# A decoder layer on eight cores: causal mask and subtractions moved to GpSimd, both tail tiles side by side

## The chip, the cores and the metric

The kernel runs as one program on the 8 cores of one Trainium2 chip. Two cores share one of the four items, each takes half of its rows, and no core talks to another. The time is the device time of the slowest core, in microseconds (us), and lower is better. Engines: PE is TensorE, DVE is VectorE, ACT is ScalarE, POOL is GpSimd, SP is SyncE.

## The reference, cut to what matters

```python
# x: (4, 512, 128): 4 items of 512 rows, 128 columns; 16 heads of 8 columns; 8 experts
R_hat = (1 + exp(v)) / (1 + exp(v - w * |i - j|))          # gate by distance
scores = relu(q @ k.T) * R_hat, masked above the diagonal
x = x + softmax(scores / sqrt(8)) @ v @ Wo + bo             # q, k, v of layernorm(x)
x = x + xattn(layernorm(x), context)                        # 77 context rows, one head
f = layernorm(x); a = (f * ln_scale + ln_bias) @ attn_w.T + attn_b + f   # twice-normed f
h = gelu(a @ w1[e] + b1[e]); e_out = h @ w2[e] + b2[e]      # expert by position of the tile
x = x + gelu(e_out @ next_w.T + next_b)
```

## The kernel before, in words

Each core owns two tiles of 128 query rows, A (earlier) and B (later), of one batch item. Heads go in groups of four (R = 4, G = 4), so there are 8 **units**. Units 0 to 3 are A's: two 128-wide key blocks, one shared slot (X) and A's own, the diagonal one. Units 4 to 7 are B's: three key blocks, the last one diagonal. The shared slot X serves A on one kind of core and B on the other; per-head factors merge it in later.

One unit goes through these steps. PE makes the scores of four heads in PSUM banks 0 to 3 (`scores`, L1029 and L1034). DVE multiplies them by the gate and takes the row maximum (`gates`, L716 and L728, a fused instruction that reads PSUM and one SBUF operand), into `zbuf`. DVE then takes relu and subtracts the maximum (`shifts`: L760, two 128x512 instructions with two SBUF operands, in units 0 to 3; L765, four of 128x384, in units 4 to 7). PE transposes `zbuf` into banks 4 and 5 in turn (`turn_unit`, L1053) and adds a matrix of -1e30 above the diagonal by one bf16 matmul (L1057; L1071 in the last unit). ACT takes the exponential into `probT` (`prob`, L513). PE multiplies with the values (`values`, L1114 and L1120), ACT copies the sums (`o_copy`, L528), PE turns them back (`turn_context`), ACT saves them (`ctx_save`).

The order on each engine is written out by hand and nothing is reordered. PE's loop over u is: `scores(u+1)`, `values(u-1)`, `turn_unit(u, ...)`, `turn_context(u-1)`, and a small product for the cross-attention. `scores(u+1)` overwrites banks 0 to 3 and so waits until all gates of unit u are done. ACT's loop is `o_copy(u-1)`, then (in unit 3) `x_tops`, which scales the maxima that the gates of unit 4 need (L503), then the exponentials. The last unit (7) goes head by head (`last_gate`, `last_shift`, `turn_last`, `last_prob`, `first_values`, `last_values`, `turn_first`).

POOL has little: constants, the gate's diagonal mask (`mask_gate`, L332), the head masks of q (`mask_q`, L340), the residual plus bias (L354), a scaled weight (L355), the factors of A's merge (`merge_ax`, L364 to L367), A's merged context (`stage("context")`, L378 and L390), and the powers of -0.5 of the norms in the tail (L396 for one column, L400 for two).

The tail takes each tile through: `context_sum`, `context_turn`, `context_copy`, `attn_out`, `attn_stats`, `attn_rstd`, `xscore`, `xmax`, `xprob`, `xprob_turn`, `xprob_copy`, `xout`, `xout_add`, `xout_bn`, `xout_stats`, `xout_rstd`, `fnorm` and `flat`, `fnorm_turn`, `fnorm_copy`, `xattn`, `xattn_copy`, `up` (L1187), `hidden` (gelu, L567), `next` (L1204), `act`, `y`. A dictionary, `A_AT`, hangs A's first stages into units 5 and 6, so A runs ahead: its `attn_out` and `xscore` stand in unit 6 on PE, and its up and next products stand before B's. Between them PE folds w2 with next_w (`w2n_products`, L1009).

SP issues all loads at the start and the two stores at the end. The change leaves SP's queue as it is.

## Time and profile before

| what | us |
|---|---|
| median of 3 runs (62.08 to 62.39) | 62.1 |
| the profiled execution's own time | 62.61 |
| its span on core 0, the slowest | 60.6 |
| spans of cores 0 to 7 | 60.6, 59.7, 60.2, 59.1, 60.2, 59.0, 60.3, 59.1 |
| busy: PE, DVE, ACT, POOL | 51.7, 40.5, 36.5, 17.1 |

The granted TensorE clock was 1.000 on all eight cores. Busy times are sums over the span; which engine sets the pace differs by stage, so the chain of waits and the timelines of single engines are what to read. A matmul in float32 shows as two entries (x2), a transpose as one.

### The profile page before, as it was taken

How to read it: one execution, taken by the hardware profiler on the slowest of the kernel's cores; microseconds unless marked ns; L12 is line 12 of the kernel's file. 1: busy time of each engine (PE TensorE's matmuls, PEld its weight loads, DVE VectorE, ACT ScalarE, POOL GpSimd, SP SyncE). 2: the span in 40 equal slices, each digit the busy share in tenths (PEclk: the TensorE clock that was granted, in tenths of full speed). 3: DMA queues.
4: the chain of work that ended last, by engine and by line, in shares of the span. 5: the costliest groups of instructions: out<-in, count | busy, mean ns of one | idle time of the engine just before them, and what ended most of it. 6: DMA issues, size and time to landing. Idle time of an engine off the chain costs nothing.

```text
span 60.6 us, 1513 instructions; the slowest of 8 cores (59.0 to 60.6 us)
## 1 busy us (share of the span) xinstructions
PE 51.7 (85%) x527; PEld 40.7 (67%) x527; DVE 40.5 (67%) x183; ACT 36.5 (60%) x97; POOL 17.1 (28%) x40
## 2 busy tenths in 40 slices
PE   0899798959999997693999999999999798996920
PEld 0899595949978781562655648788589647995910
DVE  0047915599999995089999999994837846544010
ACT  0813999899999382381283663766941676731710
POOL 5807522399267028200010800023000800300000
PEclk9999999999999999999999999999999999999999
DMA  0696601568795599787995000000000000000101
GB/s 0 179 209 164 226 1 36 22 126 92 134 141 53 92 283 263 121 119 128 258 370 235 19 0 11 0 0 0 0 0 0 0 5 0 11 0 0 43 0 43
DMA packets 6347, 5.13 MB, mean 85 GB/s; under 512 B 450, under 2 KB 5954, under 8 KB 6340
## 3 DMA queue, kind: packets, MB, share of 16 engines
q1 hardware_dynamic: 6052, 4.83, 37.3%
q10 hardware_dynamic: 288, 0.21, 1.1%
q8 instruction: 4, 0.07, 0.5%
q14 instruction: 3, 0.02, 0.1%
...
## 4 chain that ended last, share of the span: by engine, by line
PE 65%; DVE 12%; DMA 7%; issue 5%; ACT 4%; POOL 1%; ACTq 1%; DVEq 0%
PE bank L1053 11%; DMA small<-in_small 7%; PE bank L1034 6%; PE bank L1029 5%; PE bank L1114 4%; PE bank L1120 4%; DVE zbuf L728 4%; PE bank L1204 4%; PE bank L1187 3%; DVE zbuf L716 3%; PE bank L1069 3%; PE bank L936 3%; PE bank L1009 2%; PE bank L1057 2%; ACT probT L513 2%
## 5 line engine op out<-in xcount | busy, mean ns | idle before, releaser
L513 ACT ACTIVATE probT<-bank 128x512 f32<-128x512 f32 x17 | 9.9, 594 | 2.0 <-PE bank L1057 1.0
L1053 PE MATMUL bank<-ident,zbuf 128*128 128x128 f32 x68 | 9.5, 279 | 0.3
L936 PE MATMUL bank<-ident 128*128 128x128 f32 x36 | 7.7, 376 | 1.7 <-POOL ident L295 1.7
L1053 PEld LDWEIGHTS bank<-ident,zbuf 128*128 128x128 f32 x68 | 7.4, 141 | 2.1 <-issue 1.1
L728 DVE CUSTOM_DVE_ANT_0 zbuf<-bank,gate,m_xb 128x384 f32<-128x384 f32 x12 | 6.7, 613 | 2.3 <-ACT m_xb L503 2.3
L936 PEld LDWEIGHTS bank<-ident 128*128 128x128 f32 x36 | 6.9, 283 | 1.8 <-POOL ident L295 1.7
L528 ACT COPY o_sb<-bank 128x256 f32<-128x256 f32 (+1 forms) x7 | 2.3, 325 | 7.7 <-PE bank L1114 5.3
L716 DVE CUSTOM_DVE_ANT_0 zbuf<-bank,gate 128x128 f32<-128x128 f32 x28 | 6.2, 283 | 0.7 <-PE bank L1029 0.7
L430 ACT ACTIVATE gate<-range_ax,neg_v,small 128x256 f32<-128x256 f32 x12 | 6.3, 597 | 0.0
L760 DVE SCALAR_TENSOR_TENSOR zbuf<-zbuf,m_ax 128x512 f32<-128x512 f32 x8 | 5.2, 692 | 0.1
...
L1034 PE MATMUL bank<-kT,q_m 32*128 32x384 f32 x32 | 3.7, 533 | 1.0 <-DVE m_b L728 1.0
L765 DVE TENSOR_SCALAR zbuf<-zbuf,m_b 128x384 f32<-128x384 f32 x12 | 4.2, 415 | 0.1
L400 POOL TENSOR_TENSOR t_rstd<-t_rstd,mhalf 128x2 f32<-128x2 f32 x2 | 1.4, 700 | 9.2 <-DVE t_rstd L800 9.2
L1029 PE MATMUL bank<-kT,q_m 32*128 32x128 f32 x64 | 2.9, 294 | 0.8 <-DVE m_ax L716 0.7
L1114 PE MATMUL bank<-probT,v_all 128*9 128x128 f32 x64 | 2.7, 274 | 0.9 <-issue 0.9
L567 ACT ACTIVATE hid<-bank,side 128x128 f32<-128x128 f32 x8 | 2.3, 368 | 1.7 <-PE bank L1187 1.7
L340 POOL TENSOR_SCALAR q_m<-q_all,mask_c 128x384 f32<-128x384 f32 x3 | 2.7, 905 | 2.0 <-ACT q_all L453 2.0
L1029 PEld LDWEIGHTS bank<-kT,q_m 32*128 32x128 f32 x64 | 2.2, 185 | 1.5 <-issue 1.3
L1114 PEld LDWEIGHTS bank<-probT,v_all 128*9 128x9 f32 x64 | 1.3, 89 | 2.6 <-issue 2.3
L657 DVE BATCH_NORM_STATS2 stats<-res 128x6 f32<-128x128 f32 x4 | 0.9, 276 | 2.9 <-DMA res<-in_rows 2.9
L1187 PE MATMUL bank<-xat,w 128*128 128x128 f32 x16 | 2.2, 279 | 0.6 <-issue 0.6
...
## 6 DMA issues: line engine op xcount, KB each, us to landing
...
```

Of the source, the lines that this page charges most:

```text
L430: nc.scalar.activation(gate[:, u, r, 0:2 * P], range_ax[:, :], ACT.Sigmoid, bias=neg_v[:, g:g + 1], scale=small[:, SM_W + g:SM_W + g + 1]) ...
L513: nc.scalar.activation(probT[:, u % 2, k * 512:(k + 1) * 512], bank_of_turn(n), ACT.Exp).then_inc(exped, 1)
L716: last = dve.tensor_tensor_reduce(zbuf[:, u % ZBUFS, z:z + P], bank[:, r, k * P:(k + 1) * P], weight[:, ::-1], 1.0, 0.0, ALU.mult, ALU.max ...
L728: last = dve.tensor_tensor_reduce(zbuf[:, u % ZBUFS, r * 3 * P:(r + 1) * 3 * P], bank[:, r, 0:3 * P], gate[:, i, r, P:4 * P][:, ::-1], 1.0 ...
L760: dve.scalar_tensor_tensor(out=z, in0=z, scalar=0.0, in1=top, op0=ALU.max, op1=ALU.subtract).then_inc(shifted, 1)
L765: dve.tensor_scalar(z, z, 0.0, m_b[:, r, u - G:u - G + 1], ALU.max, ALU.subtract).then_inc(shifted, 1)
L936: mm(bank[:, b, 0:P], ident[:, :], ident[:, :], start=True, stop=True)
L1029: last = mm(bank[:, r, k * P:(k + 1) * P], q_m[rows_of[r], i, k * P:(k + 1) * P], kT[rows_of[r], k * P:(k + 1) * P], start=True, stop=True)
L1034: last = mm(bank[:, r, 0:3 * P], q_m[rows_of[r], i, 2 * P:3 * P], kT[rows_of[r], P:4 * P], start=True, stop=True)
L1053: last = mm(bank_of_turn(n)[:, r * P:(r + 1) * P], zbuf[:, u % ZBUFS, at:at + P], ident[:, :], start=(r == 0), stop=(r == R - 1 and not di ...
L1114: last = mm(bank[32 * r:32 * r + VW, O_BANK, k * P:(k + 1) * P], v_all[:, slot, G * r + i, :], probT[:, u % 2, k * 512 + r * P:k * 512 + ( ...
L1187: mm(bank[:, UP_BANK[t][c], 0:P], w1[:, t * FF + c * P:t * FF + (c + 1) * P], xat[:, t, :], start=True, stop=True).then_inc(done["up"][t], 1)
```

## The change

- **Mask.** The bf16 mask matmuls go, except in heads 2 and 3 of the last unit. In their place POOL clears `probT` above the diagonal after the exponential: `mask_prob(u)`, one 128x512 select for each of units 0 to 6, and `mask_last_prob(r)`, 128x128, for heads 0 and 1 of unit 7. `values` waits for it (`prob_masked`) before the diagonal block.
- **Subtractions.** POOL takes the X half of units 2 and 3 (`shift_x`, four 128x128 instructions) and three heads of four of units 4 to 7 (`shift_head`, 128x384). DVE keeps the rest. The gates of units 4 to 6 now signal head by head.
- **POOL's order.** After `mask_gate(2)`: `mask_prob(0)`, `shift_x(2)`, `mask_gate(3)`, `mask_prob(1)`, the two residual sums, `shift_x(3)`, `mask_prob(2)`, `merge_ax`; then for u = 4 to 7: three `shift_head(u, r)`, then `mask_prob(u-1)`; after that `merge_b` and the last two masks.
- **ACT.** `x_tops` moves ahead of `o_copy(2)`.
- **A's merge** (`stage("context")`) goes from POOL to DVE, three instructions behind unit 5's shift.
- **Tail.** A's `attn_out` and `xscore` move from unit 6 to behind `turn_first`; every later stage runs for A and then for B. `xout_rstd` is split into four one-column powers. The bias of out_b is added by DVE and not by PE.

```diff
+    POOL_AX = (2, 3)
+    POOL_HEADS = 3
+    def vector_shifts(u):
+        return sum(2 - (v in POOL_AX) if is_ax(v) else R - POOL_HEADS for v in range(u))
+    def pool_shifts(u):
+        return sum(int(v in POOL_AX) if is_ax(v) else POOL_HEADS for v in range(u))
+    MASKED_LATE = 2
...
-        A_AT = {"context": (5, "early"), "context_sum": (6, "mid"), "context_turn": (6, "early"),
-                "context_copy": (6, "early"), "attn_out": (6, "end"), "xscore": (6, "end")}
+        A_AT = {"context": (5, "late"), "context_sum": (6, "mid"), "context_turn": (6, "early"),
+                "context_copy": (6, "early")}
...
-        UP_BANK = ((1, 2, 0, TAIL_BANK), (1, 2, TAIL_BANK, 4))
+        UP_BANK = (1, 2, 4, TAIL_BANK)
...
+            def shift_x(u):
+                pool.wait_ge(x_gated, POOL_AX.index(u) + 1)
+                for r in range(R):
+                    z = zbuf[:, u % ZBUFS, r * P:(r + 1) * P]
+                    last = pool.tensor_scalar(z, z, 0.0, m_ax[:, 0, r, u:u + 1], ALU.max, ALU.subtract)
+                last.then_inc(pool_shifted, 1)
+            def shift_head(u, r):
+                if u == LAST:
+                    pool.wait_ge(last_gated, r + 1)
+                else:
+                    pool.wait_ge(head_gated, R * (u - G) + r + 1)
+                z = zbuf[:, u % ZBUFS, r * 3 * P:(r + 1) * 3 * P]
+                pool.tensor_scalar(z, z, 0.0, m_b[:, r, u - G:u - G + 1], ALU.max, ALU.subtract
+                                   ).then_inc(pool_shifted, 1)
+            def mask_prob(u):
+                k = turns_of(u) - 1
+                pool.wait_ge(exped, first_turn(u) + k + 1)
+                own = probT[:, u % 2, k * 512:(k + 1) * 512].rearrange("p (r n) -> p r n", n=P)
+                pool.affine_select(out=own, in_=own, compare_op=ALU.is_ge, fill=0.0, base=0,
+                                   pattern=[[0, R], [1, P]], channel_multiplier=-1).then_inc(prob_masked, 1)
...
             mask_gate(2)
+            mask_prob(0)
+            shift_x(2)
             mask_gate(3)
+            mask_prob(1)
             pool.wait_ge(ld_side, 16)
             pool.wait_ge(ld_context, 16)
             for t in range(2):
                 pool.tensor_tensor(res_bo[:, t, :], res[:, OWN[t], :], mat["bo"], ALU.add).then_inc(biased, 1)
-            pool.tensor_scalar(awT_s[:, :], mat["awT"], col["ln_scale"], 1.0, ALU.mult, ALU.mult
-                               ).then_inc(aw_scaled, 1)
+            shift_x(3)
+            mask_prob(2)
...
+            def xout_rstd(t, which):
+                pool.wait_ge(done["xout_stats"][t], 2 - which)
+                pool.tensor_tensor(t_rstd[:, t, 1, which:which + 1], t_rstd[:, t, 1, which:which + 1], mhalf[:, 0:1],
+                                   ALU.pow).then_inc(done["xout_rstd"][t], 1)
             merge_ax()
-            stage("context", 0)
+            for u in range(G, UNITS):
+                for r in range(POOL_HEADS):
+                    shift_head(u, r)
+                mask_prob(u - 1)
+                if u == G:
+                    pool.tensor_scalar(awT_s[:, :], mat["awT"], col["ln_scale"], 1.0, ALU.mult, ALU.mult
+                                       ).then_inc(aw_scaled, 1)
             merge_b()
+            for r in range(MASKED_LATE):
+                mask_last_prob(r)
             stage("attn_rstd", 0)
-            stage("xout_rstd", 0)
             stage("attn_rstd", 1)
-            stage("xout_rstd", 1)
+            xout_rstd(0, 1)
+            xout_rstd(0, 0)
+            xout_rstd(1, 1)
+            xout_rstd(1, 0)
...
             for u in range(LAST):
+                if u == G - 1:
+                    x_tops()
                 if u >= 1:
                     o_copy(u - 1)
                 for name in a_tail(u, "early"):
                     stage(name, 0)
-                if u == G - 1:
-                    x_tops()
                 prob(u, 0)
                 if u == 0:
                     v_copy()
@@ -617,7 +659,6 @@
                     wo_key_copy()
                 if u == 3:
                     xval_copy()
-            stage("res1_copy", 0)
             last_prob(0)
             o_copy(LAST - 1)
             last_prob(1)
@@ -625,20 +666,21 @@
             factors("b")
             last_prob(2)
             last_prob(3)
-            stage("xprob", 0)
             last_o_copy()
-            stage("xprob_copy", 0)
             stage("context_copy", 1)
-            w2n_copy(0)
+            stage("res1_copy", 0)
             stage("res1_copy", 1)
             attn_c_copy()
+            stage("xprob", 0)
+            stage("xprob", 1)
+            w2n_copy(0)
+            load_table(ACT.Gelu)
+            w2n_copy(1)
             stage("fnorm_copy", 0)
-            stage("xprob", 1)
-            load_table(ACT.Gelu)
+            stage("fnorm_copy", 1)
             stage("hidden", 0)
-            w2n_copy(1)
+            stage("hidden", 1)
             stage("act", 0)
-            stage("hidden", 1)
             stage("act", 1)
...
+                if name == "context":
+                    dve.wait_ge(factor_ax, 1)
+                    dve.wait_ge(ctx_saved, G)
+                    whole = "p r g w -> p (r g) w"
+                    by_x, by_a = (factor[:, k, :].rearrange("p (h o) -> p h o", o=1).to_broadcast([P, H, VW])
+                                  for k in range(2))
+                    dve.tensor_tensor(part_a[:, :, :, :].rearrange(whole), ctx_ax[:, 1, :, :, :].rearrange(whole), by_a,
+                                      ALU.mult)
+                    link(dve.scalar_tensor_tensor(
+                        out=part_x[:, 0, :, :, :].rearrange(whole), in0=ctx_ax[:, 0, :, :, :].rearrange(whole),
+                        scalar=flag_a, in1=by_x, op0=ALU.mult, op1=ALU.mult))
+                    dve.tensor_tensor(ctx_all[:, 0, :, :, :].rearrange("p r g w -> p (r g w)"),
+                                      part_a[:, :, :, :].rearrange("p r g w -> p (r g w)"),
+                                      part_x[:, 0, :, :, :].rearrange("p r g w -> p (r g w)"), ALU.add
+                                      ).then_inc(done[name][t], 1)
...
+                    for r in range(POOL_HEADS, R):
                         shifts(u, r)
-            last_gate(0)
-            last_gate(1)
-            last_shift(0)
-            last_gate(2)
-            last_shift(1)
-            last_gate(3)
-            last_shift(2)
-            last_shift(3)
-            stage("attn_stats", 0)
-            stage("xmax", 0)
+                for name in a_tail(u, "late"):
+                    stage(name, 0)
+            for r in range(R):
+                last_gate(r)
+            last_shift(R - 1)
             early_context()
             stage("context_sum", 1)
+            stage("attn_stats", 0)
+            stage("attn_stats", 1)
+            stage("xmax", 0)
+            stage("xmax", 1)
+            dve.wait_ge(ld_row, 16)
+            dve.wait_ge(out_b_psum, 1)
+            dve.tensor_tensor(out_b[:, :], bank[0:2, 2, 0:D], next_b, ALU.add).then_inc(out_b_ready, 1)
             stage("xrec", 0)
+            stage("xprob_copy", 0)
+            stage("xrec", 1)
+            stage("xprob_copy", 1)
             stage("xout_add", 0)
             stage("xout_bn", 0)
+            stage("xout_add", 1)
             stage("xout_stats", 0)
-            stage("attn_stats", 1)
+            stage("xout_bn", 1)
+            stage("xout_stats", 1)
             stage("fnorm", 0)
             stage("flat", 0)
-            stage("xmax", 1)
-            stage("xattn_copy", 0)
-            stage("xrec", 1)
-            stage("xprob_copy", 1)
-            dve.wait_ge(out_b_psum, 1)
-            dve.tensor_copy(out_b[:, :], bank[0:2, 2, 0:D]).then_inc(out_b_ready, 1)
-            stage("xout_add", 1)
-            stage("xout_bn", 1)
-            stage("xout_stats", 1)
             stage("fnorm", 1)
             stage("flat", 1)
-            stage("fnorm_copy", 1)
+            stage("xattn_copy", 0)
+            stage("xattn_copy", 1)
             stage("y", 0)
-            stage("xattn_copy", 1)
             stage("y", 1)
...
             def turn_unit(u, k):
                 n = first_turn(u) + k
                 if n >= 2:
@@ -1043,39 +1103,40 @@
                     pe.wait_ge(k_copied, 2)
                 if n == 1:
                     pe.wait_ge(normT_dve, 1)
-                diagonal = k == turns_of(u) - 1
-                if is_ax(u):
-                    pe.wait_ge(shifted, shifts_before(u) + k + 1)
+                if u in POOL_AX and k == 0:
+                    pe.wait_ge(pool_shifted, pool_shifts(u) + 1)
+                elif is_ax(u):
+                    pe.wait_ge(shifted, vector_shifts(u) + (1 if u in POOL_AX else k + 1))
                 for r in range(R):
                     if not is_ax(u) and k == 0:
-                        pe.wait_ge(shifted, shifts_before(u) + r + 1)
+                        await_head(u, r)
                     at = k * 512 + r * P if is_ax(u) else r * 3 * P + k * P
                     last = mm(bank_of_turn(n)[:, r * P:(r + 1) * P], zbuf[:, u % ZBUFS, at:at + P], ident[:, :],
-                              start=(r == 0), stop=(r == R - 1 and not diagonal), is_transpose=True)
-                if diagonal:
-                    pe.wait_ge(causal_ready, 2)
-                    last = mm(bank_of_turn(n).rearrange("p (r n) -> p r n", n=P), ident_b[:, :],
-                              causal_b[:, :].rearrange("p (o n) -> p o n", o=1).to_broadcast([P, R, P]),
-                              start=False, stop=True)
+                              start=(r == 0), stop=(r == R - 1), is_transpose=True)
                 last.then_inc(turned, 1)
...
                     for k, slot in enumerate((SLOT_X, SLOT_A)):
+                        if k == 1:
+                            pe.wait_ge(prob_masked, u + 1)
                         for r in range(R):
...
                     if t == 0 and c == 1:
                         pe.wait_ge(out_b_ready, 1)
-                    if t == 1 and c < FC - 1:
-                        pe.wait_ge(done["hidden"][0], (1, 2, FC)[c])
-                    mm(bank[:, UP_BANK[t][c], 0:P], w1[:, t * FF + c * P:t * FF + (c + 1) * P], xat[:, t, :],
+                    if t == 0 and c == 2:
+                        pe.wait_ge(done["fnorm_copy"][1], 1)
+                    if t == 1:
+                        pe.wait_ge(done["hidden"][0], c + 1)
+                    mm(bank[:, UP_BANK[c], 0:P], w1[:, t * FF + c * P:t * FF + (c + 1) * P], xat[:, t, :],
                        start=True, stop=True).then_inc(done["up"][t], 1)
...
             turn_first()
-            stage("xprob_turn", 0)
+            stage("attn_out", 0)
+            stage("xscore", 0)
+            stage("context_turn", 1)
             w2n_products(0, (0, 1))
-            stage("xout", 0)
-            stage("context_turn", 1)
-            w2n_products(0, (2,))
             stage("attn_out", 1)
-            w2n_products(0, (3,))
             stage("xscore", 1)
             attn_c_product()
-            keep_warm(3, 1)
+            w2n_products(0, (2, 3))
+            out_b_product()
+            stage("xprob_turn", 0)
+            stage("xout", 0)
+            stage("xprob_turn", 1)
+            next_bias(0)
+            stage("xout", 1)
+            next_bias(1)
+            w2n_products(1, (0, 1, 2, 3))
+            pe.wait_ge(w2n_done, 1)
+            keep_warm(1, 2)
             stage("fnorm_turn", 0)
-            out_b_product()
             stage("xattn", 0)
-            out_b_bias()
-            stage("xprob_turn", 1)
-            keep_warm(3, 1)
-            stage("xout", 1)
-            up(0, (0, 1, 2, 3))
-            w2n_products(1, (0, 1, 2, 3))
-            next_bias(0)
-            next_bias(1)
+            stage("fnorm_turn", 1)
+            up(0, (0, 1))
+            stage("xattn", 1)
+            up(0, (2, 3))
+            up(1, (0, 1))
             next_product(0, (0, 1))
-            stage("fnorm_turn", 1)
-            next_product(0, (2, 3))
-            stage("xattn", 1)
-            up(1, (0, 1, 2, 3))
+            up(1, (2,))
+            next_product(0, (2,))
+            up(1, (3,))
+            next_product(0, (3,))
             next_product(1, (0, 1, 2, 3))
```

## Rows read from the trace of the kernel before

**Rows 1.** The page, parts 1 and 2: busy time by engine, granted TensorE clock

```profile
PE 51.7 (85%) x527; PEld 40.7 (67%) x527; DVE 40.5 (67%) x183; ACT 36.5 (60%) x97; POOL 17.1 (28%) x40
...
PEclk9999999999999999999999999999999999999999
```

**Rows 2.** The chain that ended last, in order of time: start us, us, what

```profile
19.56 0.66 PE bank L1029 x16
...
22.63 0.86 PE bank L1034 x8
...
23.83 0.92 issue
...
28.22 0.93 PE bank L1034 x8
...
32.74 0.78 PE bank L1120 x24
...
35.66 0.86 PE bank L1034 x8
...
39.55 0.22 PE bank L1148 x2
...
40.40 0.33 PE bank L1069 x3
...
44.84 0.13 PE bank L1098
...
51.22 0.89 PE bank L1187 x8
...
55.84 1.13 PE bank L1187 x8
56.97 1.07 PE bank L1204 x8
...
58.37 0.29 DVE y_out L881
```

**Rows 3.** Timeline of ACT: start us, us, line; in brackets idle before, releaser

```profile
16.44 0.58 ACT L513 ACTIVATE probT<-bank 128x512 f32<-128x512 f32 x1
...
25.21 0.37 ACT L528 COPY o_sb<-bank 128x256 f32<-128x256 f32 x1 [2.05 <-PE bank L1114]
25.48 0.31 ACT L503 ACTIVATE m_xb<-m_ax,small 128x16 f32<-128x16 f32 x1
```

**Rows 4.** Timeline of DVE: unit 4, and the tail

```profile
25.92 0.62 DVE L728 CUSTOM_DVE_ANT_0 zbuf<-bank,gate,m_xb 128x384 f32<-128x384 f32 x1 [2.34 <-ACT m_xb L503]
...
28.20 1.41 DVE L765 TENSOR_SCALAR zbuf<-zbuf,m_b 128x384 f32<-128x384 f32 x4
...
55.40 0.34 DVE L877 TENSOR_SCALAR xat<-bank,attn_c 128x128 f32<-128x128 f32 x1
```

**Rows 5.** DVE's line L760: duration ns min/median/max, first and last start us

```profile
L760 DVE SCALAR_TENSOR_TENSOR zbuf<-zbuf,m_ax x8: 677/688/737, 13.2 to 22.9; 128x512 f32<-128x512 f32 x8
```

**Rows 6.** POOL's line L340: duration ns min/median/max, first and last start us

```profile
L340 POOL TENSOR_SCALAR q_m<-q_all,mask_c x3: 588/591/1537, 11.5 to 13.4; 128x384 f32<-128x384 f32 x3
```

**Rows 7.** Timeline of PE on core 3: the values of unit 2

```profile
22.96 0.62 PE L1114 MATMUL bank<-probT,v_all 128*9 128x128 f32 x16
```

**Rows 8.** Timeline of POOL

```profile
12.19 0.64 POOL L332 TENSOR_SCALAR_AFFINE_SELECT gate<-gate 128x512 f32<-128x512 f32 x1
...
18.88 0.37 POOL L355 TENSOR_SCALAR awT_s<-side 128x128 f32<-128x128 f32 x1
22.36 1.30 POOL L364 TENSOR_SCALAR below_m<-m_ax,small 128x16 f32<-128x16 f32 x1 [3.11 <-DVE m_ax L716]
...
24.05 0.30 POOL L366 TENSOR_SCALAR below<-below_m 128x16 f32<-128x16 f32 x1
...
41.51 0.58 POOL L396 TENSOR_TENSOR t_rstd<-t_rstd,mhalf 128x1 f32<-128x1 f32 x1 [1.13 <-DVE t_rstd L800]
47.19 0.70 POOL L400 TENSOR_TENSOR t_rstd<-t_rstd,mhalf 128x2 f32<-128x2 f32 x1 [5.10 <-DVE t_rstd L800]
```

99 lines of the change are left out of this document (46 added, 53 removed).

## The prediction

> **What bounds the kernel now.** I read the page first. PE is busy 51.7 us of 60.6, no other engine is near it, and the clock is granted in full in every slice [rows 1]. But a busy PE is a mean over stages, so I went on to the chain that ended last, in order of time [rows 2]. Three stretches are to be seen in it.
>
> In A's units the chain lies on PE: the scores of unit 3 start at 19.56 and those of unit 4 at 22.63, 3.07 us a unit. Then something else takes over. PE stands still for 0.92 at 23.83, in the middle of the values of unit 2, with no wait of the program behind it ("issue"). On core 3 the same 16 matmuls run through in 0.62 [rows 7], and core 3's span is 1.5 us shorter. ACT's copy of those sums therefore starts at 25.21 only, the scaled maxima follow at 25.48 [rows 3], and DVE, idle for 2.34, starts unit 4's gates at 25.92 [rows 4]. The scores of unit 5 wait for these gates until 28.22 [rows 2].
>
> In B's units a round takes 3.72: 28.22 to 35.66 is two of them [rows 2]. DVE is full there (four gates and four subtractions of 1.41 in all, the next gate at once [rows 4]), and PE nearly so. Unit 6 also carries A's output and scores, from 39.55 to 40.40.
>
> The tail starts where the last transposed sums are ready, at 44.84 + 0.13 = 44.97 [rows 2], call it T0, and ends with B's y at 58.37 + 0.29 = 58.66, so it takes 13.7. B alone is late there; A's products are done before.
>
> **The change up to T0.** The sum is for core 0.
>
> *ACT's new order.* The scaled maxima no longer wait for the sums of unit 2. Unit 4's gates then start as soon as its scores are there. Those were ready at 22.63 + 0.86 = 23.49 [rows 2], so up to 2.4 us are to be had if PE keeps its time.
>
> *PE's masks.* One 128x512 bf16 matmul, about 0.22, goes from each of units 0 to 6.
>
> *POOL's prices.* A 128x512 select takes 0.64, a 128x128 scaling 0.37 [rows 8], a 128x384 scaling 0.59 as the shortest and median of three [rows 6]. The subtraction has other operations than these; I take the same times, 0.37 and 0.59. Below that nothing speaks for it; the upper end is the mean of L340's three, 0.91, since the third took 1.54.
>
> *The blocking.* That third one started at 13.4, beside two of DVE's L760, the first of which began at 13.2 [rows 5, 6]. The 16-column scaling at 22.36, beside the last L760 (started 22.9, ended near 23.6), took 1.30, where the next of its size took 0.30 [rows 8]. So a POOL instruction stands still until an L760 beside it is nearly over. The other way round little is seen: the longest L760 took 737 ns against 688 [rows 5], while POOL was busy with a 0.59 instruction until 13.4. I take 0.05 for a DVE instruction that meets POOL's.
>
> The Trainium skill (SBUF — State Buffer, "SBUF: two separate sides") says that the port pair shared by DVE and GpSimd is an exclusive lock for a whole instruction, and that the later one of the two waits in full. The trace agrees for POOL, not for DVE. By the rule, DVE's three merge instructions (two SBUF operands each) could wait up to 0.64 for unit 4's mask, unit 6's gates would end that much later, and my time would be some 0.3 higher.
>
> *A's units on POOL.* Unit 0's second exponential ends at 16.44 + 0.58 = 17.02 [rows 3]. DVE's L760 pairs begin 3.03 apart, from 13.2 to 22.3 [rows 5], so unit 1's holds POOL until about 17.4, so the mask is done at 18.05. PE wants it at about 17.4 and waits 0.7. Then come `shift_x(2)` (4 x 0.37, part of it under an L760, done near 20.2), `mask_gate(3)` 0.64, `mask_prob(1)` 0.64: done at 21.5, and PE, later by now, waits 0.55. Against these 1.25 stand two masks of 0.22 that are gone, so the scores of unit 4 start at about 23.5, 0.85 later than before. Unit 4's gates run from 24.4 to 26.6, 1.5 earlier than before, and are no longer what the scores of unit 5 wait for. That is PE itself: scores 0.86, half the values, the mask of unit 2 (ready at 24.9, behind `shift_x(3)`) or the 0.92 standstill, whichever is longer, the rest of the values, eight transposes, and the small products: 27.55 instead of 28.22. **Gain 0.67.** If the standstill falls behind the mask instead of beside it, 0.6 of this is lost; if it goes as on core 3, 0.6 more is gained.
>
> *B's units.* DVE's round becomes four gates and one subtraction, 2.2 + 0.35, and the loop from gates to scores to gates is some 3.1. PE's is longer: 3.72 less 0.22 for the mask is 3.5. POOL's is 3 x 0.59 + 0.64 = 2.4, but it is late by order: `mask_prob(u-1)` stands behind three heads of unit u, and the values of unit u-1 are PE's next after the scores. Head 2 is ready on POOL about 2.4 after unit u's gates begin, the mask at 3.0; PE has the scores and two thirds of the values behind it at about 3.7. So mostly hidden, and if not, each 0.1 costs 0.1. I count 0.3 in all, for unit 4, where DVE's three merge instructions hold POOL for about 0.4. Three rounds give 3 x 0.22, A's output and scores leave unit 6 (40.40 - 39.55 = 0.85 [rows 2]), and 0.3 goes: **gain 1.2.**
>
> *The last unit.* The three heads of unit 7 fit under the transposes of unit 6. But `mask_prob(6)` can only start when unit 6's third exponential ends, 0.6 after its transposes, and takes 0.64; PE has 0.33 of transposes [rows 2] and two thirds of 0.78 of values before it needs it. It waits 0.5. The masks of heads 0 and 1 are short and hidden. **Loss 0.45.**
>
> T0 comes 0.67 + 1.2 - 0.45 = 1.4 earlier.
>
> **The tail.** Before, B's xat is ready at 55.40 + 0.34 = 55.74 [rows 4], T0 + 10.8, and the end is 2.9 later: up 1.13, next 1.07 [rows 2], act and y. Two terms change. First, xat. B's score softmax no longer stands behind A's cross products on PE (-0.3, my estimate); B's norm power is the third of four of 0.58 in place of one of 0.70 right behind its statistics [rows 8] (+0.15); on PE the first half of A's up (0.89 for four chunks [rows 2]) stands ahead of B's xattn (+0.45). Together +0.3. Second, the finish. From B's xat on PE still has B's four up and four next products and A's four next products between them, at 0.22 each a chunk of two, 2.7, and then act and y, 0.6: 3.4 instead of 2.9, +0.5. **Loss 0.8**, from 0 (A's products fit into gaps) to 1.5 (half of B's stages each 0.1 later behind A's). A's earlier stages are hidden behind B's and cost nothing more; the gelu table load is off the path, since it runs while DVE and POOL make the norms.
>
> **The sum.** 1.4 - 0.8 = 0.6 less. Against the profiled execution's 62.61 that is 62.0; the median of the runs is 0.5 below that execution, and I put the change against it: 62.1 - 0.6 = **61.5 us**.
>
> **Rivals.**
> - *The masks hide.* The PE waits of 0.7, 0.55 and 0.5 would be smaller if POOL meets DVE less often; then PE loses only its own work. For it: POOL is idle for 43 us of the span [rows 1]. Against: the order is fixed and the times above leave no slack. About 1.1 less: 60.4.
> - *The tail pays for both tiles.* A no longer runs ahead, and each stage of B stands behind A's on an engine. Every stage is in order on its engine, which speaks for it; that most of B's stages alternate between engines speaks against it. Loss 1.4 in place of 0.8: 62.1, no change.
> - *POOL is late in every unit (slower).* Three heads at 0.75, midway between 0.59 and 0.91, make each mask 0.48 later. Some 0.4 of it reaches PE in each of the three rounds of B's units, and 0.4 in A's: 1.6 more, 63.1. It decides from 0.6 us of added waiting on `prob_masked`, over all units, on. For it stands the 1.54 of L340 [rows 6]; against it, that L760 runs only four times beside POOL's new work and L765 no longer four times a unit.
> - *The gates block POOL too.* The Trainium skill (Perfetto Trace Analysis, "Optimizing Scalar/DVE Operations") warns that moving work between the two might not help, since they share a port. As a mechanism here: if gates and POOL's instructions took turns, a round of B would be 2.2 + 0.35 + 2.4 = 5.0 against 3.7, four times, with A's work gone some 4 us slower, 66. Against it: the select at 12.19 ran in 0.64 right beside unit 0's gates [rows 8].
>
> **How the numbers follow.** My case 0.40, its own range 60.9 to 61.8; masks hide 0.20; tail 0.17; POOL late 0.20; gates block 0.03. Faster by over 0.5% (0.31 us, about what a measurement of this kernel can tell) is the first two, 0.60; within it the third, 0.17; slower the last two, 0.23. The range reaches from 60.3 to 63.0: it leaves out a part of the first rival, half of "POOL late" and the last.
>
> **What would show it.** Right: unit 4's gates start near 24.4 with no wait for m_xb; the scores of unit 5 near 27.5; rounds near 3.5; T0 near 43.5; PE waits on POOL's probT in units 0, 1 and 6; POOL's 128x384 at 0.59; the tail at 14.5. Wrong: rounds of 3.7 and more, waits for POOL in every unit, a POOL subtraction far from 0.59, a T0 that comes 1.4 earlier with a tail that gives back more than 1, or a standstill of PE at another place.

## The result and the profile after

The changed kernel takes 77.61 us (median of 4 runs, 77.36 to 78.25); the kernel before takes 62.25 beside it (4 runs, 62.08 to 63.08). The ratio is 1.251, with a 95% interval of 1.232 to 1.270. The profiled execution took 77.36, its span is 75.6 on core 7, and the eight cores' spans lie between 70.8 and 75.6. The forecast was 61.5 with a range of 60.3 to 63.0, so it was wrong, and in sign as well. Some executions of a kernel are more than 1.5% slower than its best, or have one die's cores behind at a lower granted clock: the times below are medians over all executions, the ratios leave such ones out and are given where enough remained.

The page of the kernel after, core 7: busy times, the granted clock in 40 slices, the chain's shares by engine, and the two groups of POOL's subtractions.

```profile
PE 59.9 (79%) x516; PEld 46.4 (61%) x516; DVE 38.4 (51%) x172; ACT 37.1 (49%) x97; POOL 45.1 (60%) x67
...
PEclk9999999999996599985558999569999955555799
...
PE 37%; POOL 35%; DVE 13%; DMA 6%; issue 4%; ACT 1%; ACTq 1%; DVEq 0%
...
L371 POOL TENSOR_SCALAR zbuf<-zbuf,m_b 128x384 f32<-128x384 f32 x12 | 18.8, 1579 | 0.6 <-DVE m_b L772 0.6
...
L361 POOL TENSOR_SCALAR zbuf<-zbuf,m_ax 128x128 f32<-128x128 f32 x8 | 6.6, 830 | 0.5 <-DVE m_ax L758 0.5
```

Against [rows 1], two things have come in. POOL holds 35% of the chain, and one of its subtractions takes 1579 ns per 128x384 and 830 per 128x128, where the forecast had 0.59 and 0.37. And the clock is no longer granted in full: slices of 1.89 us with a 5 stand at 34 to 40 us, near 25 and 48, and in a row from 60.5 to 70. A 5 means that TensorE had some half of its clock, the lower level of 1.2 GHz instead of 2.4, for most of that slice.

POOL's timeline shows what the first of these does (start, length, instruction, and in brackets idle time before it).

```profile
18.31 3.34 POOL L361 TENSOR_SCALAR zbuf<-zbuf,m_ax 128x128 f32<-128x128 f32 x4 [0.46 <-DVE m_ax L758]
21.61 0.63 POOL L345 TENSOR_SCALAR_AFFINE_SELECT gate<-gate_near 128x512 f32<-128x512 f32 x1
22.19 0.63 POOL L379 TENSOR_SCALAR_AFFINE_SELECT probT<-probT 128x512 f32<-128x512 f32 x1
...
23.65 3.22 POOL L361 TENSOR_SCALAR zbuf<-zbuf,m_ax 128x128 f32<-128x128 f32 x4
...
28.61 4.76 POOL L371 TENSOR_SCALAR zbuf<-zbuf,m_b 128x384 f32<-128x384 f32 x3
33.33 0.64 POOL L379 TENSOR_SCALAR_AFFINE_SELECT probT<-probT 128x512 f32<-128x512 f32 x1
...
34.40 4.74 POOL L371 TENSOR_SCALAR zbuf<-zbuf,m_b 128x384 f32<-128x384 f32 x3
39.10 0.63 POOL L379 TENSOR_SCALAR_AFFINE_SELECT probT<-probT 128x512 f32<-128x512 f32 x1
...
45.59 4.66 POOL L371 TENSOR_SCALAR zbuf<-zbuf,m_b 128x384 f32<-128x384 f32 x3
50.20 0.63 POOL L379 TENSOR_SCALAR_AFFINE_SELECT probT<-probT 128x512 f32<-128x512 f32 x1
```

From 18.31 to 50.83 POOL is hardly ever idle. A round of B needs 3 x 1.57 + 0.63 = 5.3 there, where PE's needs some 3.6, and the mask behind POOL's subtractions is what PE waits for. L1177 is `values` in A's units, L1185 in B's; the longest wait, 2.8, is for unit 3's mask, which stands behind unit 4's three heads:

```profile
PE bank L1177 <- POOL probT L379: 5.4, 3, 2.8
PE bank L1185 <- POOL probT L379: 2.5, 2, 1.8
```

(Of core 7: microseconds waited in all, times, and the longest.) Behind two of these waits PE also works at the lower clock: its eight transposes take 1.97 at 23.21 and at 34.58, and 1.10 at 27.85. The last transposed sums, T0 of the prediction, are ready at 54.79, not at 44.97:

```profile
54.51 0.28 PE L1159 MATMUL bank<-ident,o_sb 96*128 96x96 f32 x1
```

B's y ends 18.84 later, at 73.34 + 0.29 = 73.63, where the tail before took 13.68. So the 15.0 us that core 7's span has over the 60.6 of before are 9.8 up to T0 and 5.2 in the tail. The windows view of the kernel after gives the tail of two cores (length; busy time and instructions of PE, its loads, DVE, ACT and POOL; granted clock; DMA share; GB/s). Core 7:

```profile
54.80:73.60 18.80, 16.69 (x93) 14.44 (x92) 8.20 (x36) 8.33 (x24) 3.24 (x6) 0.73 0.00 1
```

and core 2, whose last sums were ready at 53.99:

```profile
54.00:68.80 14.80, 12.57 (x93) 10.63 (x92) 8.18 (x36) 7.96 (x24) 3.24 (x6) 1.00 0.00 2
```

The same 93 matmuls: 14.8 us at full clock, 18.8 at a mean of 0.73. DVE, ACT and POOL do the same work in nearly the same busy time. So of the 5.2 lost in core 7's tail, 1.2 is the new order and 4.0 the clock.

### The profile page after: what moved, and what is told of

It reads as the page before. It is cut to its first block, busy times and chain, and to the rows that moved or that the text cites. A ratio compares the mean times of both kernels' runs of the same rounds, so it can differ in the third digit from the quotient of the medians.

```text
span 75.6 us, 1514 instructions; the slowest of 8 cores (70.8 to 75.6 us)
## 1 busy us (share of the span) xinstructions
PE 59.9 (79%) x516; PEld 46.4 (61%) x516; DVE 38.4 (51%) x172; ACT 37.1 (49%) x97; POOL 45.1 (60%) x67
## 4 chain that ended last, share of the span: by engine, by line
PE 37%; POOL 35%; DVE 13%; DMA 6%; issue 4%; ACT 1%; ACTq 1%; DVEq 0%
POOL zbuf L371 19%; POOL zbuf L361 8%; DMA small<-in_small 6%; DVE zbuf L758 5%; PE bank L1254 4%; POOL probT L379 4%; PE bank L1114 4%; PE bank L1060 3%; PE bank L1271 3%; PE bank L1087 2%; DVE zbuf L803 2%; PE bank L1126 2%; PE bank L991 2%; PE bank L1234 2%; PE bank L1264 2%
## 5 line engine op out<-in xcount | busy, mean ns | idle before, releaser
L371 POOL TENSOR_SCALAR zbuf<-zbuf,m_b 128x384 f32<-128x384 f32 x12 | 18.8, 1579 | 0.6 <-DVE m_b L772 0.6
L1114 PE MATMUL bank<-ident,zbuf 128*128 128x128 f32 x68 | 12.2, 332 | 0.1
L1114 PEld LDWEIGHTS bank<-ident,zbuf 128*128 128x128 f32 x68 | 9.5, 170 | 2.0 <-issue 1.3
L1177 PE MATMUL bank<-probT,v_all 128*9 128x128 f32 x64 | 3.3, 291 | 5.4 <-POOL probT L379 5.4
L361 POOL TENSOR_SCALAR zbuf<-zbuf,m_ax 128x128 f32<-128x128 f32 x8 | 6.6, 830 | 0.5 <-DVE m_ax L758 0.5
L1185 PE MATMUL bank<-probT,v_all 128*9 128x128 f32 x72 | 3.7, 335 | 2.5 <-POOL probT L379 2.5
L379 POOL TENSOR_SCALAR_AFFINE_SELECT probT<-probT 128x512 f32<-128x512 f32 x7 | 4.8, 681 | 1.6 <-ACT probT L558 1.6
L1177 PEld LDWEIGHTS bank<-probT,v_all 128*9 128x9 f32 x64 | 1.0, 89 | 7.7 <-POOL probT L379 6.2
L1185 PEld LDWEIGHTS bank<-probT,v_all 128*9 128x9 f32 x72 | 1.8, 105 | 5.5 <-issue 5.2
L803 DVE SCALAR_TENSOR_TENSOR zbuf<-zbuf,m_ax 128x512 f32<-128x512 f32 x6 | 4.3, 743 | 0.1
L434 POOL TENSOR_TENSOR t_rstd<-t_rstd,mhalf 128x1 f32<-128x1 f32 x4 | 2.1, 548 | 3.4 <-DVE t_rstd L843 3.4
L1254 PE MATMUL bank<-xat,w 128*128 128x128 f32 x16 | 3.9, 393 | 0.3 <-issue 0.3
```

The costliest lines, as they stand in the source:

```text
L361: last = pool.tensor_scalar(z, z, 0.0, m_ax[:, 0, r, u:u + 1], ALU.max, ALU.subtract)
L371: pool.tensor_scalar(z, z, 0.0, m_b[:, r, u - G:u - G + 1], ALU.max, ALU.subtract).then_inc(pool_shifted, 1)
L379: pool.affine_select(out=own, in_=own, compare_op=ALU.is_ge, fill=0.0, base=0, pattern=[[0, R], [1, P]], channel_multiplier=-1).then_inc(p ...
L803: dve.scalar_tensor_tensor(out=z, in0=z, scalar=0.0, in1=top, op0=ALU.max, op1=ALU.subtract).then_inc(shifted, 1)
L1114: last = mm(bank_of_turn(n)[:, r * P:(r + 1) * P], zbuf[:, u % ZBUFS, at:at + P], ident[:, :], start=(r == 0), stop=(r == R - 1), is_trans ...
L1254: mm(bank[:, UP_BANK[c], 0:P], w1[:, t * FF + c * P:t * FF + (c + 1) * P], xat[:, t, :], start=True, stop=True).then_inc(done["up"][t], 1)
```

## Experiments

Two theories stood after this. **Price:** POOL's queue is full because `max, subtract` costs it 1.57 and not 0.59. **Clock:** the side-by-side tail loses its time to a granted clock that falls. Times in this section stand beside runs of the kernel before on the same chip (a median of 62.1 to 63.3, by chip). T0 and the tail are read from PE's and DVE's timelines, core by core, as above. The kernels ran on different chips, and a core's first gate starts anywhere between 10.4 and 13.1, by when its inputs are ready. So where two runs' T0 are compared closely, it is counted from the core's own first gate (unit 0, 128x128, on DVE).

### What POOL's instruction costs

**f1_forms** appends to the kernel before, after everything else has ended, 15 instructions on POOL:

```diff
+            pool.wait_ge(done["y"][1], 1)
+            link(pool.memset(form[:, :, :], 0.5))
...
+                pool.tensor_scalar(f[k], f[14], top, 1.0, ALU.mult, ALU.mult)
...
+                pool.tensor_scalar(f[k], f[k], 0.0, top, ALU.max, ALU.subtract)
+            pool.tensor_scalar(f[8], f[8], 1.0, top, ALU.mult, ALU.subtract)
+            pool.tensor_scalar(f[9], f[9], 0.0, top, ALU.max, ALU.mult)
+            pool.tensor_scalar(f[10], f[10], top, None, ALU.subtract)
+            pool.tensor_scalar(f[11], f[11], 0.0, None, ALU.max)
+            pool.tensor_scalar(f[12], f[12], top, 0.0, ALU.subtract, ALU.add)
+            pool.tensor_tensor(f[13], f[13], f[15], ALU.subtract)
```

> The kernel before with 15 extra instructions on GpSimd, 128x384 each, after everything else has ended, so nothing else runs beside them. If the pair of operations sets the price, max with subtract takes about 1.6 us in place or not, and mult with mult about 0.59 in place or not; the single forms say which of the two operations is the dear one. If working in place is what costs, mult with mult in place takes 1.6 too. If it was DVE beside it, all take about 0.6 here. The span grows by some 14 us for that reason alone.

POOL's timeline of f1_forms; no other engine works in this stretch:

```profile
63.48 1.14 POOL L415 TENSOR_SCALAR form<-form,m_b 128x384 f32<-128x384 f32 x2
64.60 1.14 POOL L417 TENSOR_SCALAR form<-form,m_b 128x384 f32<-128x384 f32 x2
65.73 3.12 POOL L419 TENSOR_SCALAR form<-form,m_b 128x384 f32<-128x384 f32 x2
68.84 3.10 POOL L421 TENSOR_SCALAR form<-form,m_b 128x384 f32<-128x384 f32 x2
71.93 1.57 POOL L422 TENSOR_SCALAR form<-form,m_b 128x384 f32<-128x384 f32 x1
73.49 1.57 POOL L423 TENSOR_SCALAR form<-form,m_b 128x384 f32<-128x384 f32 x1
75.05 1.24 POOL L424 TENSOR_SCALAR form<-form,m_b 128x384 f32<-128x384 f32 x1
76.27 1.16 POOL L425 TENSOR_SCALAR form<-form 128x384 f32<-128x384 f32 x1
77.42 1.58 POOL L426 TENSOR_SCALAR form<-form,m_b 128x384 f32<-128x384 f32 x1
78.98 0.99 POOL L427 TENSOR_TENSOR form<-form 128x384 f32<-128x384 f32 x1
```

A pair `mult, mult` costs 0.57, into another tile (L415) or in place (L417). `max, subtract` costs 1.56, again either way (L419, L421). `mult, subtract`, `max, mult` and `subtract, add` cost the same 1.57; one operation alone costs 1.24 (subtract) or 1.16 (max). It is the operations that set the price, not the writing in place, not the port, and not a neighbour, since DVE stood still. The kernel before has only `mult, mult` of this shape on POOL. The one execution of f1_forms took 81.96; that is the price of what is appended, some 20 us, and says nothing more.

**e1_mult** is the changed kernel with the cheap pair in the same places. It leaves the subtraction out (the shifted scores are zero wherever POOL makes them), so only its time is of use.

```diff
-                    last = pool.tensor_scalar(z, z, 0.0, m_ax[:, 0, r, u:u + 1], ALU.max, ALU.subtract)
+                    last = pool.tensor_scalar(z, z, m_ax[:, 0, r, u:u + 1], 0.0, ALU.mult, ALU.mult)
...
-                pool.tensor_scalar(z, z, 0.0, m_b[:, r, u - G:u - G + 1], ALU.max, ALU.subtract
+                pool.tensor_scalar(z, z, m_b[:, r, u - G:u - G + 1], 0.0, ALU.mult, ALU.mult
```

> The changed kernel, GpSimd's subtractions replaced by a multiplication by the same column and by 0.0 (so the shifted scores are zero where GpSimd makes them, and the softmax is flat there). Theory: the pair max, subtract is the price that I missed; then the 128x384 instruction takes 0.59, the clock stays full, and the time is my forecast's, 61.5 (60.9 to 61.8). Rival, contention of GpSimd with DVE's gates: the instruction stays at 1.5 and the time at 77. Rival, the tail or the order is at fault beside it: instruction 0.59 but time 63 to 66.

POOL's timeline on core 1:

```profile
32.36 1.71 POOL L371 TENSOR_SCALAR zbuf<-zbuf,m_b 128x384 f32<-128x384 f32 x3 [0.79 <-DVE m_b L772]
34.76 0.63 POOL L379 TENSOR_SCALAR_AFFINE_SELECT probT<-probT 128x512 f32<-128x512 f32 x1 [0.69 <-ACT probT L558]
```

Three heads take 1.71, POOL waits for its work again, and T0 is 43.13 to 43.46 on the eight cores instead of 53.99 to 56.38. The clock no longer falls before T0 either. So all that was lost up to T0 goes with the price; how much of it was POOL's queue and how much PE's lower clock between its waits, these runs don't divide. By the sum: 12 x (1.58 - 0.59) + 8 x (0.83 - 0.37) = 15.5 us more in POOL's queue. The forecast T0 of 43.5 and the measured 54.8 are 11.3 apart; the other 4 could fit into idle time that POOL would have had; this is a reading and not a measurement.

The time did not follow: 65.89 (65.02 to 66.09, 5 runs) against 62.12, where about 61.5 was expected; it is the last rival's, a cheap instruction and 63 to 66. The tails are 14.85 to 14.86 on five cores, 16.23 and 16.38 on two and 18.85 on core 7. What is left after the price is the tail, and the core with the longest one sets the time.

### Undoing the parts one by one

**e2_sub_back** takes all subtractions back to DVE and keeps the masks on POOL and the new tail:

```diff
-    POOL_AX = (2, 3)
-    POOL_HEADS = 3
+    POOL_AX = ()
+    POOL_HEADS = 0
...
-            shift_x(2)
...
-            shift_x(3)
```

> The changed kernel with all subtractions back on DVE; the masks stay on GpSimd, the maxima's scaling first on ScalarE, the tail side by side. Theory: most of the 15.4 us goes, the rest is a little under the kernel before: masks save up to 0.22 in each of 7 units, the tail loses 0.8: 61.5 to 62.5. Rival, masks on GpSimd are late by themselves: 64 or more, with PE waiting on probT.

It took 66.68 (64.66 to 67.05, 4 runs) against 62.12, above what was expected, and in the range of the rival "masks late". But PE waits for masks for 1.1 to 1.2 in all here, and T0 is 43.35 to 44.16, not later than before (43.4 to 45.0); the tail is 14.85 to 14.87 on three cores and 16.16 to 16.45 on five. So it says the same as e1_mult: past the price, the tail is what costs.

**e7_head1** and **e10_head2** put one head and two heads of each of B's units on POOL, and the rest on DVE, with all else as changed:

```diff
-    POOL_AX = (2, 3)
-    POOL_HEADS = 3
+    POOL_AX = ()
+    POOL_HEADS = 1
```

> The changed kernel with one head of four on GpSimd in units 4 to 7 and none of units 2 and 3. GpSimd then needs 1.58 + 0.64 = 2.2 us a unit where PE needs 3.6. Theory (GpSimd's sum per unit against PE's round decides): T0 within 0.3 of that with no head there (43.7), rounds about 3.6. Rival (any subtraction there delays, by its 1.58 in line ahead of the mask): T0 1 us later or more.

> The changed kernel with two heads of four on GpSimd in units 4 to 7 and none of units 2 and 3. GpSimd needs 2 x 1.58 + 0.64 = 3.8 us a unit against PE's 3.6. Theory: just over the edge, T0 0.3 to 1.5 later than with one head (43.4), far from the 54.8 of three heads. Rival, cost per instruction in line ahead of the mask rather than per unit: each head costs four times 1.58, T0 near 50.

With one head the time is 66.28 (66.02 to 67.01, 3 runs) against 63.21 and T0 is 43.07 to 43.82: one subtraction at 1.57 hides in POOL's idle time. With two, the one execution took 68.23 against 62.42 and T0 is 45.6 to 46.6, over two microseconds later, where 0.3 to 1.5 was expected. On core 1, whose clock never fell, it is 45.74. POOL's timeline on core 1 of e10_head2 shows why:

```profile
29.93 3.11 POOL L371 TENSOR_SCALAR zbuf<-zbuf,m_b 128x384 f32<-128x384 f32 x2
33.00 0.63 POOL L379 TENSOR_SCALAR_AFFINE_SELECT probT<-probT 128x512 f32<-128x512 f32 x1
33.77 3.29 POOL L371 TENSOR_SCALAR zbuf<-zbuf,m_b 128x384 f32<-128x384 f32 x2
37.02 0.63 POOL L379 TENSOR_SCALAR_AFFINE_SELECT probT<-probT 128x512 f32<-128x512 f32 x1
```

3.11 + 0.63 is 3.7 a round, or 4.0 from mask to mask here, beside PE's 3.6. The queue is full with two heads, and with three it is the bound by 1.7 a round. Why two heads already cost 2.3 and not 1.5 is open.

**e3_xtops** is the kernel before with one step of ACT's order moved, as the change moves it:

```diff
+                if u == G - 1:
+                    x_tops()
                 if u >= 1:
                     o_copy(u - 1)
                 for name in a_tail(u, "early"):
                     stage(name, 0)
-                if u == G - 1:
-                    x_tops()
```

> The kernel before with one edit, the scaling of the maxima ahead of the copy of unit 2's sums on ScalarE. DVE then starts unit 4's gates as soon as its scores are there (about 23.5 in place of 25.9), and the scores of unit 5 wait for PE alone: 1 to 1.4 us less, 60.9. Rival, PE's own queue with its standstill takes the wait over: 0.3 less or nothing.

It took 61.25 (60.62 to 62.43, 6 runs) against 62.12: the ratio is 0.983, 0.978 to 0.988. The gain is under 2%, but clear of the noise, and it beats both kernels; 60.9 was expected. ACT's timeline on its slowest core, core 3:

```profile
22.55 0.32 ACT L503 ACTIVATE m_xb<-m_ax,small 128x16 f32<-128x16 f32 x1
24.43 0.37 ACT L528 COPY o_sb<-bank 128x256 f32<-128x256 f32 x1 [1.57 <-PE bank L1114]
```

and DVE's:

```profile
21.79 1.30 DVE L760 SCALAR_TENSOR_TENSOR zbuf<-zbuf,m_ax 128x512 f32<-128x512 f32 x2
23.19 0.62 DVE L728 CUSTOM_DVE_ANT_0 zbuf<-bank,gate,m_xb 128x384 f32<-128x384 f32 x1
```

The scaled maxima are ready at 22.87, and unit 4's gates begin at 23.19, where they began at 25.92 [rows 4]. The standstill of PE in the values is still there on this core (0.64 us of "issue" at 23.32 in its chain), but no gate waits behind it any more. T0 is 42.15 to 42.85 on all cores, a mean of 42.6 against 44.1 before, and the spread between cores, 43.4 to 45.0 before, is gone. From the first gate it is 31.7 against 33.3. Of these 1.5 the medians of the times show 0.9.

**e6_mask_pool** adds to e3_xtops the causal mask on POOL, for units 0 to 6, and leaves A's output and the tail as before:

```diff
+            def mask_prob(u):
...
+            mask_prob(3)
+            mask_prob(4)
             stage("context", 0)
+            mask_prob(5)
+            mask_prob(6)
...
-                if diagonal:
-                    pe.wait_ge(causal_ready, 2)
-                    last = mm(bank_of_turn(n).rearrange("p (r n) -> p r n", n=P), ident_b[:, :],
...
+                        if k == 1:
+                            pe.wait_ge(prob_masked, u + 1)
```

> The kernel before with the maxima's scaling first (that alone gave 61.25) and the masks of units 0 to 6 on GpSimd; subtractions on DVE and tail as before. Theory: each mask is 0.22 off PE, but units 0 and 6 wait 0.6 each for it, so nothing is left: 61.0 to 61.5. Rival, the masks are a gain by themselves: 60.5 or less. Other rival, the waits spread over all units: 62.

It took 63.94 (62.25 to 65.09, 12 runs) against 63.21. The ratio is 0.997, 0.986 to 1.008, but from two executions only, so most of what x_tops had gained seems gone, though this interval just touches that of e3_xtops. In ten of the twelve executions one or two cores' mean clock fell to 0.966 to 0.973; of the kernel before beside it, one core's fell in three of 17.

The tails are all 13.68. T0 is 43.13 to 44.58 on six cores and 46.3 on cores 1 and 4, whose clock had fallen on the way: on core 1 at 20 to 23 us, right behind a wait of 1.8 for a mask, but on core 4 at 8 to 12, before the first mask at 18.68. On the undisturbed six T0 is 32.9 from the first gate, 1.2 later than in e3_xtops. PE's waits on core 3 name two causes, neither of which e3_xtops has:

```profile
PE bank L1126 <- POOL probT L349: 1.1, 1, 1.1
PE bank L1050 <- DVE m_b L744: 0.9, 3, 0.3
```

The first is unit 0's mask. The second is B's scores, which wait for DVE's gates: DVE's subtractions beside the masks have become longer (up to 790 ns for 415, shown further down), and DVE's round is late. By this estimate from the waits, the seven masks save PE 7 x 0.22 = 1.5 of its work and bring about 2.0 on core 3. e2_sub_back shows the same pair of waits (1.1 to 1.2 for masks, 1.6 to 1.9 for gates) and stands at 33.0 from the first gate. e1_mult, which takes subtractions off DVE at a low price, waits 1.6 to 1.8 for masks but has no such wait for gates, and stands at 32.5.

### The tail and the clock

**e5_tail_only** is e2_sub_back with the causal mask on PE again: what is left of the change is x_tops, A's merge on DVE, A's output behind the last unit, and the tail.

```diff
-            mask_prob(0)
-            mask_prob(1)
-            mask_prob(2)
...
-                mask_prob(u - 1)
...
+                if k == turns_of(u) - 1:
+                    pe.wait_ge(causal_ready, 2)
+                    last = mm(bank_of_turn(n).rearrange("p (r n) -> p r n", n=P), ident_b[:, :],
```

> The side-by-side tail, A's later attention output and the new order of the maxima's scaling, with causal mask on PE and all subtractions on DVE as before, so GpSimd is out of it. Theory: T0 near 43.3 (42.9 with the scaling first, less A's 0.85 in unit 6, plus A's merge on DVE), tail 14.86 at full clock and up to 18.8 where it falls: 62 at best and 65 to 67 on a core with a fallen clock. Rival, the clock falls only with GpSimd's waits: full clock on all cores and 61 to 61.5.

It took 65.50 (65.31 to 66.15, 4 runs) against 63.21. The tails are 14.85 to 14.86 on four cores and 16.21, 17.27, 18.74 and 18.82 on the others. No tail of the old order, on any core of the traces of the kernel before, e3_xtops, e6_mask_pool or f1_forms, took more than 13.81. T0 is 42.2 to 42.9 on four cores and 44.1 to 45.0 on four: two of these began their first gate at 12.70 and 13.00, and the other two show a standstill of PE ("issue") of 1.5 and 1.7 in the values. PE's timeline on core 1 at the place where the clock falls:

```profile
46.78 0.30 PE L1220 MATMUL bank<-ident,xprob 128*77 128x128 f32 x1 [0.26 <-ACT xprob L597]
47.46 0.49 PE L1223 MATMUL bank<-xval,xprobT 77*128 77x128 f32 x2 [0.38 <-DVE xprobT L902]
...
48.44 0.79 PE L1223 MATMUL bank<-xval,xprobT 77*128 77x128 f32 x2
```

and on core 3, which kept its clock:

```profile
48.07 0.30 PE L1220 MATMUL bank<-ident,xprob 128*77 128x128 f32 x1 [0.26 <-ACT xprob L597]
48.75 0.49 PE L1223 MATMUL bank<-xval,xprobT 77*128 77x128 f32 x2 [0.38 <-DVE xprobT L902]
...
49.73 0.49 PE L1223 MATMUL bank<-xval,xprobT 77*128 77x128 f32 x2
```

Both cores come to this point through the same instructions and the same waits of the same length, 1.29 apart. On core 1 the next pair then takes 0.79 instead of 0.49, and its page shows six slices of 1.59 us at the lower level behind it:

```profile
PEclk9999999999999999999999999999997555555999
```

On core 3 nothing happens. So nothing that the kernel does just ahead tells the two cores apart; what does is open. Over all executions the order of the tail tells: in e1_mult, e2_sub_back, e5_tail_only, e7_head1 and e10_head2, 17 executions in all, at least two cores' mean clock fell every time, to 0.92 on the worst in most. In the 48 executions of the kernel before beside the experiments, it fell to 0.972 or 0.973 on a single core in five. So the old order is not free of it, but the new one brings it every time.

**e4_after_warm** puts a filler product whose result nobody reads into each of three of these waits in the changed kernel (`keep_warm(b, n)` issues n of them into bank b):

```diff
             w2n_products(0, (2, 3))
+            keep_warm(3, 1)
             out_b_product()
+            keep_warm(3, 1)
             stage("xprob_turn", 0)
+            keep_warm(3, 1)
             stage("xout", 0)
```

> The changed kernel with three idle 128x128 products more on PE in its tail, where PE waits for the two softmaxes. Theory: the tail's second loss is the clock. On the cores where the clock fell, the tail took 18.8 us from T0 to the last y; where it stayed full, 14.86. If the three products keep it full, every core's tail is about 15.0, T0 stays near 54.8, and the time falls from 77.6 to 73 or 74. Rival, the clock falls because of what PE did before T0: no change on the slowest cores.

It took 77.05 (74.68 to 78.94) against 63.21, a ratio of 1.196 (1.181 to 1.210). Five cores kept the clock in the tail, two of them did in the changed kernel, and the rest took 16.11, 19.01 and 19.03. The expected 73 or 74 was missed, but the run decides nothing: three products do not hold the clock on every core, and two cores and five can differ by chance.

**e8_tail_warm** puts more of it, twelve products in five places, into e5_tail_only:

```diff
+            keep_warm(3, 2)
             out_b_product()
+            keep_warm(3, 3)
             stage("xprob_turn", 0)
+            keep_warm(3, 3)
             stage("xout", 0)
...
             stage("fnorm_turn", 0)
+            keep_warm(1, 2)
             stage("xattn", 0)
             stage("fnorm_turn", 1)
+            keep_warm(1, 2)
             up(0, (0, 1))
```

> The side-by-side tail alone (GpSimd out of it, as in the run before of that name) with twelve idle 128x128 products more on PE, in five places where PE waits in the tail: 2, 3 and 3 ahead of and around the two softmaxes, 2 and 2 around the norm. Theory: the clock falls where PE waits in this tail, so with these gaps filled it stays full on all cores and every tail takes 15.0 to 15.5: about 62. Rival, the clock falls for another reason: four of eight cores still at 16.2 to 18.8 and 65.

It took 62.40 (61.90 to 64.13, 10 runs) against 62.42: 0.998, 0.994 to 1.003. The tail is 15.53 on all eight cores. The page of core 0 has no slice below 9:

```profile
PEclk9999999999999999999999999999999999999999
```

A tail 0.67 longer than the bare one at full clock (14.86), whose clock never falls, takes 3 us off the slowest core. In nine of the ten executions every core kept its clock, in one two cores fell to 0.953. The chip is not the reason: e10_head2 ran on the same one without fillers, and seven of its tails took 16.2 to 18.9. So the clock theory holds: it is the clock that makes the tails of 16 to 19.

**e9_after_warm2** and **e11_mult_warm** put the same fillers into the changed kernel and into e1_mult.

> The changed kernel with the same twelve products. Theory: the tails of all cores between 15.0 and 15.5, T0 as in the changed kernel, 54 to 56.5, and the time 72.5 to 74: what is left over the kernel before is GpSimd's queue alone. Rival: tails of 16 to 19 as before, 77.

> The changed kernel with both causes taken out together: GpSimd's subtractions replaced by the cheap multiplication pair (shifted scores zero where GpSimd makes them, as in the earlier run), and twelve idle products in the tail. Theory: nothing else is wrong, T0 near 43.3 and tails of 15.5 with full clock on all cores, so 62 to 62.5, the kernel before within 0.5%. Rival, a third cause: 63 or more, or a T0 beyond 44.

e9_after_warm2: 76.38 (75.67 to 78.0) against 62.42, a ratio of 1.216 (1.205 to 1.228), where 72.5 to 74 was expected. The tail is 15.52 to 15.54 on seven cores, so the fillers did there what they should, and 16.88 on core 0, which now sets the span with 74.4. Its page:

```profile
PEclk9999999999999999997579999998555799999999
```

The clock falls at some 52 us, 3 before T0, where PE waits for POOL and no filler stands, and the tail begins on the lower level. T0 is 53.9 to 55.8 on the eight cores, as without fillers, and the clock falls before T0 on all of them: that part of the loss comes with POOL's queue and stays.

e11_mult_warm: 64.34 (63.41 to 64.43) against 63.31, a ratio of 1.012 (0.996 to 1.028). With price and clock both out of the way, the change can't be told from the kernel before. But 62 to 62.5 was expected, and what came is the rival's: 63 or more and a T0 beyond 44. All tails are 15.53 and the clock is full. T0 is 43.1 to 44.2 on six cores but 44.6 and 45.2 on cores 0 and 1, later than anywhere in e1_mult. A third cause in the change is not behind it. Unit 0's first gate, core 1 of e11_mult_warm and core 1 of e1_mult:

```profile
12.73 0.29 DVE L758 CUSTOM_DVE_ANT_0 zbuf<-bank,gate 128x128 f32<-128x128 f32 x1 [0.67 <-PE bank L1082]
```

```profile
10.81 0.29 DVE L758 CUSTOM_DVE_ANT_0 zbuf<-bank,gate 128x128 f32<-128x128 f32 x1 [0.67 <-PE bank L1082]
```

From there to T0 both take 32.47. Of all eight cores of e1_mult and seven of e11_mult_warm the same stretch takes 32.47 to 32.63, and only core 0 of e11_mult_warm 32.90, with a standstill of PE of 0.6. The late T0 is a late start. Counted like this, the way from the first gate to the last y takes 46.9 in the kernel before (33.3 + 13.7, means of the cores), 45.4 in e3_xtops and 48.1 in e11_mult_warm, with the fillers' 0.67 in it. With e1_mult's 32.5 and a tail of 14.86 the change would take 47.3, an estimate: with both causes gone it still gains nothing.

## Why the prediction was wrong, step by step

**POOL's prices** is the step that failed: "The subtraction has other operations than these; I take the same times, 0.37 and 0.59." It named the doubt and then bounded it at 0.91, from rows that all hold `mult, mult`. The measured 1.57 and 0.83 lie outside both ends. A row of another operation can't bound this one, and the trace of before had no other pair of this shape on POOL. It had one of 16 columns, L366 with `min, mult`, at 0.30 [rows 8]; at that width nothing of the price is seen (in the kernel after, 0.28 beside 0.27 for `mult, mult`). With 1.57, the prediction's own formula for POOL's round reads 3 x 1.57 + 0.64 = 5.35 instead of 2.4, against PE's 3.5; that alone would have turned the forecast. The rival "POOL is late in every unit" was the right mechanism, priced at 1.6 us in place of some 11.

**The clock** was no step at all. It was granted in full in every slice [rows 1], and the text took that as given. In the changed kernel it fell on every core, between the waits for POOL's masks and, on six of eight, in the tail. On the slowest core it cost 4.0 in the tail. This is the second term that the sum had at nothing.

**The tail** as an order was mis-sized only slightly: 0.8 longer (0 to 1.5) was forecast; 14.86 - 13.68 = 1.18 was measured at full clock. "The tail pays for both tiles" is closer to the truth than my own case.

**ACT's new order** was right, and is the whole gain: the wait for m_xb is gone, and T0 comes 1.5 earlier in the mean by this step alone. The text had 0.67 for all of A's units, the masks' waits there taken off.

**T0 at 43.5** came out right once the price is taken away (43.1 to 43.5 in e1_mult), but by luck: its terms missed both ways. From the first gate, in the mean over undisturbed cores: 33.3 before, 31.7 with x_tops, 32.9 with the masks beside it (1.2 back), 32.5 with POOL's subtractions at the cheap price (33.0 without them). A's merge on DVE and A's output out of unit 6 give about 0.2 (31.5 in e8_tail_warm against 31.7 in e3_xtops), where the output alone was put at 0.85. The waits for masks were forecast well: 0.7, 0.55 and 0.5 in units 0, 1 and 6, and 1.0 in A's and 0.6 in B's were measured in e1_mult. What "gain 1.2" for B's units lacked is that DVE's subtractions grow beside the masks, so that the gates hold up PE.

**The blocking** was read on one side only: "The trace agrees for POOL, not for DVE." DVE waits too. The kernel before had this line for DVE's subtractions of B's heads:

```profile
L765 DVE TENSOR_SCALAR zbuf<-zbuf,m_b x12: 412/415/421, 28.2 to 36.7; 128x384 f32<-128x384 f32 x12
```

(shortest, median and longest, in ns). The three of units 4 to 6 that stay on DVE in the kernel after:

```profile
L808 DVE TENSOR_SCALAR zbuf<-zbuf,m_b x3: 407/573/849, 29.8 to 42.5; 128x384 f32<-128x384 f32 x3
```

and in e6_mask_pool, core 3, where POOL has none of the subtractions:

```profile
L781 DVE TENSOR_SCALAR zbuf<-zbuf,m_b x12: 406/414/790, 26.2 to 35.6; 128x384 f32<-128x384 f32 x12
```

So a DVE instruction that meets POOL's can take 0.43 more, not 0.05. But it matters which one it meets. In the kernel after, the longest, 0.85, began with POOL's mask at 33.33, and a short one ran in the middle of one of POOL's subtractions:

```profile
33.34 0.85 DVE L808 TENSOR_SCALAR zbuf<-zbuf,m_b 128x384 f32<-128x384 f32 x1
42.54 0.41 DVE L808 TENSOR_SCALAR zbuf<-zbuf,m_b 128x384 f32<-128x384 f32 x1
```

```profile
41.90 1.56 POOL L371 TENSOR_SCALAR zbuf<-zbuf,m_b 128x384 f32<-128x384 f32 x1
```

The Trainium skill (SBUF — State Buffer, "SBUF: two separate sides") says that the shared port pair goes to whichever starts first, a GpSimd instruction or a DVE instruction in a two-port mode (or with two SBUF inputs), for the whole instruction, and that the other fully blocks. For the masks the trace agrees in direction: 0.85 and 0.79 for 0.41. For the subtraction it does not: 0.41 within POOL's 1.56, no longer than alone. Beside POOL's full queue this was a side matter; in e6_mask_pool, whose queue is not full, it comes back as PE's wait for the gates, 0.9 of the 2.0 that the masks bring on core 3.

"The gates block POOL too", 66 us, did not happen: POOL's 1.57 is the same beside DVE's gates and alone (f1_forms).
